# Feed-forward part of an attention and mixture-of-experts kernel: expert weights spread by DMA, rounds over all groups, routing two steps ahead, down projections two units late

## The edit

The weights of all 6 experts of a step are transposed by TensorE and copied by ScalarE in one row each, stored by a DMA to memory (`w_rows`), and read back by 6 DMAs that spread each row over 128 partitions; the matmuls with `unit_rows_r` and ScalarE's 6 copies are gone. Steps go over all 4 groups in round 0 and then all in round 1. Tokens are transposed, split in parts and routed two steps ahead (three buffers). The gate product has two PSUM banks, and the down products come two units after their unit with three `hid_w` buffers. The mean square moves from VectorE to ScalarE, with one more small instruction on GpSimd. `stage_x`, which copied tokens on GpSimd, and the `keep_warm` matmuls at the end of attention are gone.

```diff
-        steps = [(2 * pair + q, rnd) for pair in range(NG // 2) for rnd in range(C) for q in range(2)]
+        steps = [(g, rnd) for rnd in range(C) for g in range(NG)]
...
+            def expert_weights(s):
+
+                q = s % 2
+                sp.wait_ge(wraw_copied, s + 1)
+                sp.dma_start(w_rows[q], w_raw[q][RAW:RAW + E, :]).then_inc(w_sent[q], 16)
+                if s >= 2:
+                    wait_from_1(sp, silu_w_done, E * (s - 1))
+                sp.wait_ge(w_sent[q], 16 * (s // 2 + 1))
+                for e in range(E):
+                    sp.dma_start(wb_sb[q][:, e, :], w_rows[q, e].rearrange("(o t) -> o t", o=1).broadcast_to((P, GW))).then_inc(wb_in[q][e], 16)
...
             def rms(s):
-                power(rms_inv, ms, ms_done, s + 1, rms_done)
+                wait_from_1(pool, ms_done, s + 1)
+                pool.tensor_scalar(ms_eps[:], ms[:], FF_EPS, None, ALU.add).then_inc(eps_done, 1)
+                pool.wait_ge(eps_done, s + 1)
+                pool.tensor_tensor(rms_inv[:], ms_eps[:], minus_half[:], ALU.pow).then_inc(rms_done, 1)
...
                     wait_from_1(pool, silu_done, N * s + NS + e + 1)
-                    wait_from_1(pool, wb_copied, E * s + e + 1)
+                    pool.wait_ge(wb_in[s % 2][e], 16 * (s // 2 + 1))
...
-                    if e == 0 and s:
+                    if e == 0 and s > 1 and steps[s - 2][1] == C - 1:
+                        rstd_end(steps[s - 2][0])
+                    if e == 2 and s:
                         rms(s - 1)
...
+            rstd_end(NG - 2)
             rms(len(steps) - 1)
             rstd_end(NG - 1)
...
-            def weights_t(s, q):
+            def weights_t(s):
+                q = s % 2
                 act.wait_ge(wT_done, s + 1)
-                act.copy(w_t[q][0:3 * E, :], wT_bank).then_inc(wT_copied, 1)
-            def copy_weights(s, e):
-
-                act.wait_ge(wb_done, E * s + e + 1)
-
-                wait_from_1(act, silu_w_done, E * s + e - 1)
-                act.copy(wb_sb[e % 2][:], wb_bank).then_inc(wb_copied, 1)
+                act.copy(w_t[q][0:3 * E, :], wT_bank[0:3 * E, :]).then_inc(wT_copied, 1)
+                if s >= 2:
+                    act.wait_ge(w_sent[q], 16 * (s // 2))
+                act.copy(w_raw[q][RAW:RAW + E, :], wT_bank[RAW:RAW + E, :]).then_inc(wraw_copied, 1)
...
+            def mean_square(s):
+                wait_from_1(act, ysum_done, s + 1)
+                wait(act, eps_done, s)
+                for t in range(GT):
+                    last = act.activation(squares[:, t, :], y_sum[s % 2][:, t, :], ACT.Square, scale=float(D) ** -0.5, accum_out=ms[:, t:t + 1])
+                last.then_inc(ms_done, 1)
...
+                    if u == 0 and s + 1 < len(steps):
+                        weigh(s + 1)
+                    if u == (2 if s == 0 else 1) and ahead:
+                        low_part(s + 2)
+                    if u in (4, 5) and ahead:
+                        route(s + 2, steps[s + 2][1], (0,) if u == 4 else (1, 2))
                     if s:
                         behind(s - 1, u)
-                    if u in (5, 6, 7) and s + 1 < len(steps):
-                        route(s + 1, steps[s + 1][1], (u - 5,))
+                    if u == 2 and s > 1:
+                        end(s - 2)
+            end(len(steps) - 2)
             for u in range(N):
                 behind(len(steps) - 1, u)
+            end(len(steps) - 1)
...
-            gate(0, 0, 0)
+            gate(0, 0)
+            gates(1)
             transpose_o(B - 1, 1, 0)
-            up(0, 0, 0)
+            up(0, 0)
+            weights_t(0)
             transpose_o(B - 1, 1, 1)
-            gate(0, 0, 1)
+            gate(0, 1)
             transpose_norm(B - 1)
-            keep_warm(WARM_END, ident_bf[:], 0)
             project(B - 1)
...
-                    if NS + 1 < u + 1 < N:
-                        expert_weights(s, q, u + 1 - NS)
...
-                    if u == 0:
+                    if u < 2:
                         if s:
-                            down_expert(s - 1, 1 - q, E - 1)
-                    elif u == 1:
+                            down_expert(s - 1, E - 2 + u)
+                    elif u == 2:
 
                         wait_from_1(pe, wT_copied, s + 1)
-                        expert_weights(s, q, 0)
...
                     else:
-                        down_expert(s, q, u - 3)
...
+                        down_expert(s, u - 4)
+                    if u == (1 if s == 0 else 0) and s + 2 < len(steps):
+                        transposes(s + 2)
+                    if u == 3:
+                        if s + 1 < len(steps):
+                            weights_t(s + 1)
+                        if s + 2 < len(steps):
+                            gates(s + 2)
+            for e in (E - 2, E - 1):
+                down_expert(len(steps) - 1, e)
```

More of the change, by code:

```diff
@@ L47 @@
 ROWS_EXP = ROWS_MAX + 2 * HU
-FW_FIRST, FW_REST = 8, 14
+FW_FIRST, FW_REST = 8, 13
 QSCALE = float(HD) ** -0.5
@@ L58 @@
 ROUTER_FIRST = 6
+RAW = 32
+NF = 3
 def program(nc, x, Wq, bq, Wk, Wv, Wo, bo, router_W, router_b, gate_bias, exp_Wup, exp_bup, exp_Wg, exp_bg,
             exp_Wdown, exp_bdown, share_Wup, share_bup, share_Wg, share_bg, share_Wdown, share_bdown, norm_w,
-            ident_c, causal_c, alibi_c, unit_c, before_c, signs_c, out):
+            ident_c, causal_c, alibi_c, before_c, signs_c, out):
     ctx = ExitStack()
@@ L266, in program @@
         wt_ready = sem("wt_ready")
-        xin_ready = sem("xin_ready")
+        wtok_zero = sem("wtok_zero")
+        wraw_copied = sem("wraw_copied")
+        w_sent = [sem(f"w_sent{q}") for q in range(2)]
+        wb_in = [[sem(f"wb_in{q}{e}") for e in range(E)] for q in range(2)]
+        eps_done = sem("eps_done")
         fT_done = sem("fT_done")
@@ L645, in batch @@
                 exps(4 * b, 0)
+                if last:
+                    high_part(0)
                 exps(4 * b + 1, 1)
@@ L651, in batch @@
                 if last:
-                    act.wait_ge(xin_ready, 1)
-                    high_part(0, 0)
+                    high_part(1)
                 copy_av(b, p, 1)
                 exps(4 * b + 3, 1)
+                if last:
+                    router_tanh(0)
                 if not last:
@@ L702, in silu_of @@
             def silu_of(s, u):
                 act.wait_ge(gate_done, N * s + u + 1)
-                if u < NS:
-                    wait_from_1(act, silu_w_done, E * s + u - 1)
-                elif u < NS + 2:
+                if NS <= u < NS + 2:
                     wait_from_1(act, hid_done, N * s + u - 1)
-                act.activation(silu[u % 2][:], gate_bank, ACT.Silu, bias=gate_b[:, weights_of(u):weights_of(u) + 1]).then_inc(silu_done, 1)
+                else:
+                    wait_from_1(act, silu_w_done, E * s + (u - 1 if u < NS else u - NS - 1))
@@ L712, in _ @@
+                act.activation(silu[u % 2][:], gate_bank[u % 2], ACT.Silu, bias=gate_b[:, weights_of(u):weights_of(u) + 1]).then_inc(silu_done, 1)
+            def mean_square(s):
[4 more added lines that the diff above has]
+                last.then_inc(ms_done, 1)
             copy_av(B - 1, 1, 3)
@@ L725, in _ @@
                     silu_of(s, u)
-                    if u == 0:
[L727 to L731, removed]
+                    if u == 1 and s + 2 < len(steps):
+                        high_part(s + 2)
+                    if u == 3 and s:
+                        mean_square(s - 1)
+                    if u == 4 and s + 1 < len(steps):
+                        weights_t(s + 1)
@@ L733, in _ @@
+                    if u == 7 and s + 2 < len(steps):
+                        router_tanh(s + 2)
+            mean_square(len(steps) - 1)
         @block.vector
@@ L902, in batch @@
                         normalise(b - 1, k // 4)
+                    if k == 5 and last:
+                        low_part(0)
+                    if k == 10 and last:
+                        route(0, 0, range(3))
+                        low_part(1)
                 if not last:
                     split_m(b + 1)
-                if last:
-                    low_part(0, 0)
                 if behind:
@@ L982, in _, with rms_norm, end_scale @@
             layernorm(B - 1)
+            weigh(1)
             def add_residual(s, g, q, rnd):
                 wait_from_1(dve, down_done, (E + 1) * (s + 1))
-                src = x1[:, g * GT:g * GT + GT, :] if rnd == 0 else y_out[q][:]
+                src = x1[:, g * GT:g * GT + GT, :] if rnd == 0 else y_out[g][:]
                 dve.tensor_tensor(y_sum[q][:], down_bank[q].rearrange("p (t d) -> p t d", t=GT), src, ALU.add).then_inc(ysum_done, 1)
[L989 to L993, removed]
-                                                    op0=ALU.mult, op1=ALU.add, accum_out=ms[:, t:t + 1])
-                last.then_inc(ms_done, 1)
-            def rms_norm(s, q):
```

(84 more changed lines are left out.)

150 lines of the change are left out of this document (59 added, 91 removed).

## What the kernel has to compute

```python
# x: 8 x 256 tokens of 128. First attention with a layer norm, then:
for j in range(2):                                   # C rounds
    gate = xf @ router_W[j] + router_b[j]            # 6 experts
    _, ids = top_k(gate + gate_bias[j], 2)
    weights = softmax(where(selected(ids), gate, -inf))
    h = xf @ exp_Wup[e] + exp_bup[e]                 # each expert e, every token
    h = silu(h @ exp_Wg[e] + exp_bg[e]) * h
    eo = h @ exp_Wdown[e] + exp_bdown[e]
    combined = sum_e weights[:, e] * eo[e]
    s = the same with the shared weights, twice      # share_Wup has two halves
    y = xf + combined + share_out
    xf = y * rsqrt(mean(y * y) + 1e-6) * norm_w[j]
out = layernorm(x + xf)
```

## Baseline

| what | value |
|---|---|
| median of three runs | 351.81 us |
| the profiled execution: its time, its span | 351.46 us, 349.7 us |
| TensorE busy in the span | 315.8 us (90%) |
| VectorE, GpSimd, ScalarE busy | 71%, 48%, 46% |
| busy in 250 to 270 us: TensorE, VectorE, ScalarE, GpSimd | 19.86, 16.89, 9.43, 11.84 us |
| the same in 310 to 330 us | 19.86, 14.57, 9.04, 9.62 us |
| granted TensorE clock between 190 and 330 us | 1.00 of full speed |
| DMA share of the 16 engines in 250 to 270 us | 0.05 |

### Profiler output for the unedited kernel

The page is one execution under the profiler, slowest core; times in us unless marked ns, Lnnn a source line. Parts: engine busy times, 40 slices in busy tenths (PEclk is TensorE's granted clock), DMA queues, the critical chain, the costliest instruction groups (busy, mean ns, idle before and its releaser), DMA issues.

```text
span 349.7 us, 6354 instructions
## 1 busy us (share of the span) xinstructions
PE 315.8 (90%) x2255; PEld 247.4 (71%) x2271; DVE 248.2 (71%) x594; ACT 160.0 (46%) x273; POOL 169.6 (48%) x244
## 2 busy tenths in 40 slices
PE   7888798999999999798999898999999989989970
PEld 4765655666776667565888787988778878878750
DVE  4658355778787787557467778688879867677884
ACT  2721344545555556565435444454354443534510
POOL 4940133864534645661725428337275252642742
PEclk9999679999999999999999999999999999999995
DMA  6667874030312300000000000000100100000010
GB/s 190 203 197 267 286 233 108 5 96 2 94 39 58 96 4 3 7 2 1 2 0 0 2 0 2 1 0 2 31 0 3 31 2 0 2 0 0 2 31 30
DMA packets 20541, 17.74 MB, mean 51 GB/s; under 512 B 2206, under 2 KB 18178, under 8 KB 20510
## 3 DMA queue, kind: packets, MB, share of 16 engines
q1 hardware_dynamic: 20012, 17.10, 15.9%
q10 hardware_dynamic: 498, 0.23, 0.3%
HBM read 9.73 MB, written 7.41 MB: 49 GB/s over the span
## 4 chain that ended last, share of the span: by engine, by line
PE 50%; DVE 18%; POOL 10%; SPq 9%; issue 7%; DMA 2%; ACT 2%; POOLq 0%; DVEq 0%; ACTq 0%
PE banks L1212 13%; PE banks L1246 8%; PE banks L1142 5%; POOL silu_w L566 5%; PE banks L1169 4%; PE banks L1151 3%; DVE hid_w L971 3%; SPq L416 3%; DVE y_out L1000 3%; POOL hid_sum L558 3%; PE banks L1140 3%; POOL rms_inv L545 2%; DVE x_end L1011 2%; PE banks L1195 2%; PE banks L1155 2%
## 5 line engine op out<-in xcount | busy, mean ns | idle before, releaser
L1212 PE MATMUL banks<-f_hi,up_gate 128*128 128x512 f32 x256 | 94.8, 405 | 0.0
L789 DVE TENSOR_REDUCE m_neg<-banks 128x2 f32<-128x512 f32 (+1 forms) x96 | 64.5, 687 | 29.0 <-PE banks L1142 27.9
L566 POOL TENSOR_TENSOR silu_w<-silu,wb_sb 128x512 f32<-128x512 f32 x48 | 61.8, 1295 | 32.5 <-ACT silu L709 32.5
L618 ACT ACTIVATE probs<-banks 128x1024 f32<-128x1024 f32 x64 | 48.4, 808 | 37.0 <-PE banks L1151 37.0
L1246 PEld LDWEIGHTS banks<-down_w,hid_w 128*128 128x128 f32 x384 | 49.6, 191 | 8.2 <-DVE hid_w L971 4.8
L1212 PEld LDWEIGHTS banks<-f_hi,up_gate 128*128 128x128 f32 x256 | 48.3, 189 | 8.5 <-issue 0.2
L1246 PE MATMUL banks<-down_w,hid_w 128*128 128x128 f32 x384 | 51.4, 276 | 1.6 <-DVE hid_w L971 1.1
L971 DVE SCALAR_TENSOR_TENSOR hid_w<-banks,b_cols,silu_w 128x512 f32<-128x512 f32 x48 | 35.8, 747 | 21.6 <-POOL silu_w L566 12.5
L1142 PE MATMUL banks<-k_st,q_st 104*128 104x512 f32 x96 | 47.8, 534 | 3.4 <-issue 3.4
L709 ACT ACTIVATE silu<-banks,gate_b 128x512 f32<-128x512 f32 x64 | 44.1, 689 | 14.2 <-PE banks L1212 11.2
L1212 PE MATMUL banks<-f_lo,up_gate 128*128 128x512 f32 x128 | 50.2, 392 | 0.0
(11 more groups left out here) (166 smaller groups left out, 515.4 us busy)
## 6 DMA issues: line engine op xcount, KB each, us to landing
q_st<-qk_rows SPq DMA_DIRECT2D x8, 384.0 KB
k_st<-qk_rows SPq DMA_DIRECT2D x32, 96.0 KB
x_sb<-in_L_attn_x_dram SPq DMA_DIRECT2D x4, 256.0 KB, 3.9
qk_rows<-qk_parts SPq DMA_DIRECT2D x2, 512.0 KB, 3.2
qk_rows<-qk_parts SPq DMA_DIRECT2D x1, 1024.0 KB, 4.6
qk_rows<-xb_sb SPq DMA_DIRECT2D x1, 1024.0 KB, 4.6
qk_rows<-x SPq DMA_DIRECT2D x1, 1024.0 KB, 6.4
out_dram<-xb_sb SPq DMA_DIRECT2D x4, 256.0 KB, 2.2
```

What stands on the lines that cost most here:

```text
L566: pool.tensor_tensor(silu_w[e % 2][:], silu[e % 2][:], wb_sb[e % 2][:], ALU.mult).then_inc(silu_w_done, 1)
L618: act.activation(probs[r][:, lo:lo + w], bank, ACT.Exp).then_inc(exp_done, 1)
L789: dve.tensor_reduce(dst, max_bank[k % 2].rearrange("p (h k) -> p h k", h=heads), AX.X, ALU.max, negate=True).then_inc(max_done, 1)
L1212: last = pe.matmul(bank, w, f[q][:], start=(k == 0), stop=(k == 2))
```

## Timing with the edit

Run time went down by 3.3%.

The kernel after takes 341.09 us (median of 4 runs, 340.48 to 341.72), the kernel before beside it on the same chip 352.25 us. The ratio is 0.967 with a 95% interval of 0.964 to 0.970: 11.2 us faster. The profiled execution has a span of 338.7 us, 11.0 us less than before.

A forecast was written before the change was run, and what follows sets the result against it. TensorE was taken to bound the feed-forward part. The sum 351.8 - 17.5 - 1.5 + 3 + 1.5 + 3 = 340.3 us was lowered to 339.5 us, since the waiting may vanish entirely; range 333 to 346 us.

The forecast's parts named there:

- TensorE bounds a step, and 2.5 us of it go (17.5 us over seven periods): Feed-forward steps: TensorE's chain sets the 22.47 us, which falls to 19.9 us; 17.5 us between first and last `hid_sum`.
- the matmuls (1.4 us a step) and the waits (1.4 us): Feed-forward step: 6 spreading matmuls at 0.24 us go, 1.4 us, and most of some 1.4 us of TensorE waiting is hidden.
- The second gate bank hides a part of the old waiting: Feed-forward step: with later down products and earlier routing, it should hide most of some 1.4 us of waiting; no own size.
- The earlier routing hides a part of it: Feed-forward step: with second gate bank and later down products, it should hide most of some 1.4 us of waiting; no own size.
- The last step brings 1.5 us more: Last feed-forward step, after the last `hid_sum`: about 1.5 us saved beyond the 17.5 us of the 7 periods.
- In the first step nothing covers store and load by DMA, 3 us: First feed-forward step: storing the expert weights and loading them back by DMA is exposed and adds 3 us.
- Routing two groups within the last attention batch adds 1.5 us: End of attention: routing two groups inside the last attention batch lengthens the kernel by 1.5 us.
- At the end the output of the group before stands ahead of the last residual, 3 us: Kernel end: the previous group's output on VectorE and its norm on GpSimd delay the last residual, adding 3 us.
- The way to a slower kernel, spreads that land late in every step: Every step: six spreads take 23 us in a row plus the store; step about 23.5 us, kernel about 360 us; slower 0.06.

## Afterwards

### Why the prediction was right, and where it missed

The forecast was 339.5 us, a fall of 12.3 us; it fell by 11.2 us. The direction and the size were right. A step is one group of 512 tokens in one round, 8 units; it is measured from one `hid_sum` (GpSimd's sum of the two shared units) to the next. The parts of the sum one by one:

**TensorE bounds a step, and 2.5 us of it go (17.5 us over seven periods): right for a middle step, 2.84 us of 22.47 us; the 18.0 us over seven periods came out close in part by luck.** The first period gained only 0.07 us (21.28 us before, 21.21 us after), and the last two gained 6.6 us together, partly since transposes and router products that stood there are now made at the start. A new step in the middle is 19.63 us, and TensorE is busy through all of it. The chain of waits of the kernel after shows that it never leaves TensorE (start, us, what):

```profile
219.91 1.39 PE banks L1230 x6
221.30 0.89 PE banks L1275 x8
222.19 1.39 PE banks L1230 x6
223.58 0.89 PE banks L1275 x8
224.47 1.39 PE banks L1230 x6
225.86 0.89 PE banks L1275 x8
```

Eight times 1.39 us for gate and up products (L1230), seven times 0.89 us for down products (L1275) and about 2.1 us of bias, transposes and router products make 19.4 us; a few groups of gate and up products take up to 1.48 us.

**The main cause of the 11 us: the six spreading matmuls of a step are gone and, at the same time, the down products come two units after their unit, so that TensorE doesn't wait in their place.** With both put back into the kernel after, the step took 22.07 us, so the two are 2.44 of the 2.84 us. Each is needed. The kernel after took 8.3 us more with six matmuls a step put back and 8.8 us more with the down products one unit late; with both it took 14.0 us more. The old kernel with the matmuls and ScalarE's copies of their results left out gained only 3 us: the waits of TensorE's weight loads at the down products grew from 4.5 to 10.3 us in 100 us. In the old order a matmul removed turns into waiting, because the down product stands one unit behind its silu, GpSimd product (1.3 us) and VectorE product (0.75 us), and that distance shrinks when the unit gets shorter.

The prediction reckoned the matmuls (1.4 us a step) and the waits (1.4 us) as two sums that simply add. The total was right, since the change does both; taken as separate gains they'd have misled.

**The second gate bank hides a part of the old waiting: this reason was wrong.** Between 190 and 290 us of the kernel before, TensorE never waited for a silu. With one bank the kernel after took 8.5 us more, but there the silu stands behind the squares that the change moved to ScalarE, and behind the `g_tanh` of the routing, which waits for VectorE. The bank covers these delays of the new kernel. It is needed, and its 8.5 us can't be added to the others as a gain over the old kernel.

**The earlier routing hides a part of it: likely, and not shown.** TensorE's loads waited for `y_out` for 3.6 us in 100 us of the kernel before, and never in a kernel with the new order of the steps and the transposes two steps ahead; no run put the order, the lead or the mean square back alone. Together with the second bank they are worth 0.40 us a step where the matmuls are back and the down products one unit late.

**The last step brings 1.5 us more: too much, 0.9 us.**

**In the first step nothing covers store and load by DMA, 3 us: this step failed.** The spread weights were never waited for. In the first step the store was issued at 163.44 us and the six spreads from 164.87 us, over all steps a spread lands after 3.1 to 6.2 us, and GpSimd used the first at 172.70 us, right after its own `hid_sum`. The start did get longer, by 5.2 us up to the first `hid_sum`. What the trace shows there: the routing of group 1 is now made there and stands in VectorE's queue ahead of the last sequence's residual and norm. In ScalarE's queue the tanh of that routing also stood ahead of the copy that TensorE's projection needs. With that copy put first, the first `hid_sum` came 2.05 us earlier, and the kernel still took 341.43 us, the same. TensorE's next wait, for VectorE's `f_lo`, ended 2.0 us earlier too, but it was 3.1 us long in place of 1.9 us, the granted clock fell to 0.50 behind it, and the next six gate and up matmuls with a down product took 3.97 us in place of 2.38 us: 1.6 us of the 2.0 us were lost there. That VectorE's order sets what is left of the longer start is read from the traces; no run changed it.

**Routing two groups within the last attention batch adds 1.5 us: mis-sized.** With the 3 us for DMA it made 4.5 us for the start, near the 5.2 us that the trace has, but for the wrong reason: no wait for a DMA is among them. 2.05 us of the 5.2 us went when ScalarE's copy was put ahead of the tanh: the 3.17 us wait for the copy shrank to 0.46 us, and the lower clock behind it, some 1.5 us (last section), was gone from this place. How the other 3.15 us divide between the routing moved there and the order of VectorE's queue wasn't measured.

**At the end the output of the group before stands ahead of the last residual, 3 us: right, 2.7 us.** The timeline of the kernel after:

```profile
325.49 1.38 POOL L567 TENSOR_TENSOR rstd<-var,minus_half 128x4 f32<-128x4 f32 x1 [3.14 <-DVE var L1038]
326.97 0.69 DVE L1045 TENSOR_TENSOR xb_sb<-y_end,rstd 128x512 f32<-128x512 f32 x1 [0.97 <-POOL rstd L567]
327.58 0.68 DVE L1008 TENSOR_TENSOR y_sum<-banks,y_out 128x512 f32<-128x512 f32 x1
```

The last down product ends at 325.16 us, and `y_sum`, the next reader of its bank, starts at 327.58 us, 2.4 us later; before it followed after 0.03 us. The other 0.3 us lie behind it: from `y_sum` to the start of the last `xb_sb` it is 7.82 us, before 7.53 us. (The 8.7 us that the prediction read for the old end reach to the start of that last VectorE instruction at 346.42 us; the store follows it.) VectorE waits for the norm of the group before, then scales that group's output, then comes to the last.

**The way to a slower kernel, spreads that land late in every step: it didn't happen.** The six issues take 2.7 us on SyncE and each lands after 4.4 us in the median, so they overlap; six in a row at 23 us was no estimate of them. The 360 us given for this way also leave out the 7.5 us that the prediction itself adds at start and end.

### What to carry to other kernels

Work taken off the engine that bounds a stage pays only if the waits of its in-order queue don't grow by as much: look at what each instruction behind the removed one waits for, and how far ahead its producer is. Lengthen the distance and the number of buffers with the same edit, and test them one at a time afterwards. Price both ends of the pipeline too: here the longer start and end gave back 7.9 of 18.9 us. And when a wait ahead of the bounding engine is shortened, look at how long its next wait gets, and at the clock behind it.

### What the runs showed of the hardware that was not expected

**A VectorE instruction with two operands in SBUF was held up by GpSimd.** The same three small instructions of 24 elements, in the kernel after's timeline, first while GpSimd makes two `silu_w` (172.70 to 175.22 us), then while GpSimd is idle:

```profile
172.75 2.60 DVE L974 SCALAR_TENSOR_TENSOR w_tok_s<-g_tanh,half_sel 128x24 f32<-128x24 f32 x3
...
290.43 0.36 DVE L974 SCALAR_TENSOR_TENSOR w_tok_s<-g_tanh,half_sel 128x24 f32<-128x24 f32 x3
```

The Trainium skill, page "SBUF — State Buffer", section "Who interferes with whom", says that a VectorE instruction with two SBUF inputs contends with a GpSimd instruction that reads SBUF, and calls the shared port pair an exclusive lock. With that rule the trace agrees: 2.60 us against 0.36 us, and the three end 0.13 us after GpSimd's second product. At the start this lies in the very queue that TensorE waits for.

**A wait of TensorE costs more than its length.** A down product of 8 matmuls adds 0.89 us to the chain when it follows other work and 1.16 us (1.17 us in the kernel before) right after a wait: 0.27 us more. By the timeline the eight matmuls last 1.05 us in the first case and 1.16 us in the second, so 0.16 us is that they no longer overlap the matmuls ahead of them, and 0.11 us that they take longer. The Trainium skill, page "TensorE: Matmul & The Clock Gate", section "Step-by-step: what each phase is for", says that weight loads can be pulled ahead of matmuls in flight, so that the next weights load while the present matmul runs. The 1.05 and 1.16 us are in accord with a first weight load that has no matmul to hide behind; no run separates it from other causes.

**The clock fell behind a wait, and took back what a shorter wait had won.** After the 3.17 us in which TensorE waited for the projection's input, its granted clock was 0.50 from 167 to 170 us, the lower of its two levels (1.2 GHz), and six gate and up matmuls took 2.40 us in place of 1.39 us. With the projection itself at 1.23 us, for 0.71 us in the kernel before, this is 1.5 us of the longer start. With the copy put first, that wait was 0.46 us and the clock stayed at 1.00 there; it fell to 0.50 from 177 to 179 us, after 3.1 us of waiting for `f_lo`. A row of each, the kernel after first:

```profile
167.00:168.00 1.00, 1.00 (x5) 1.00 (x6) 0.00 (x0) 0.41 (x1) 0.00 (x0) 0.50 1.01 334
```

```profile
177.00:178.00 1.00, 1.00 (x4) 0.81 (x3) 0.00 (x0) 0.34 (x1) 0.00 (x0) 0.50 0.05 12
```

The DMA share (the number behind the clock) was 1.01 in the one and 0.05 in the other, so DMA traffic isn't what the two have in common; the wait ahead of them is. In the kernel after, the clock stayed at 1.00 behind its second wait, of 1.94 us. The kernel before had `keep_warm` matmuls ahead of its projection and a clock of 1.00 from 150 to 185 us; no run put them back, so what they would save is open.
